# Vision tower on one core: where the low parts of the dense weights are made, how the second biases are multiplied, and how the dense expert's products are ordered

## The edit

`LOW_STEP` is cut from four steps to two, so six of the eight low parts (products and copies) stand behind `begin_sums` in the TensorE stream, beside the attention's token rows, instead of four. The second biases, an fp32 product of 40 rows (`gates_t` by `b2_wide`), become one fp32r product of 120 stacked rows: gates high, high and low, against biases high, low and high; `b2` is loaded 20 times in place of 5, ScalarE rounds it, and one VectorE operation with a column of signs makes the stack. `hidden` runs one chunk further ahead of `outer`. GpSimd clears the bias buffers (now in `att_prod`) behind the token sums, and its first weight split waits for the first `h_split`.

```diff
@@ -88,6 +88,7 @@
         ident = sb("ident", [P, P])
         minus_half = sb("minus_half", [P, 16])
+        group_sign = sb("group_sign", [P, 1])
         minus_ident = sb("minus_ident", [P, P], F32R)
         iota8i = sb("iota8i", [P, E], mybir.dt.int32)
         iota8 = sb("iota8", [P, E])
@@ -217,8 +218,10 @@
         gt = sb("gt", [P, 10, T])
         top_at = sb("top_at", [P, T, E], U32)
         gates = sb("gates", [P, T, E])
-        gates_t = sb("gates_t", [T * E, P])
-        b2_wide = sb("b2_wide", [T * E, T, C])
+        GROUP = T * E
+        gates_t = sb("gates_t", [3 * GROUP, P], F32R)
+        b2_wide = sb("b2_wide", [3 * GROUP, T, C], F32R)
+        gates_wide = sb("gates_wide", [P, 3, GROUP], F32R)
         choice = sb("choice", [P, 2, T, E])
         chosen = sb("chosen", [P, T + 1, E])
         later = sb("later", [P, E, E])
@@ -353,6 +356,10 @@
         att_minus_made = sem("att_minus_made")
         b2_cleared = sem("b2_cleared")
         b2_loaded = sem("b2_loaded")
+        b2_high_done = sem("b2_high_done")
+        b2_split = sem("b2_split")
+        gates_split = sem("gates_split")
+        sign_made = sem("sign_made")
         w_hi_done = sem("w_hi_done")
         w_lo_done = sem("w_lo_done")
         hidden_done = sem("hidden_done")
@@ -395,7 +402,7 @@
         GATT = GKV_STEP[NW - 1] + 1
         CLASSO = GATT + 2
         SPLIT0 = NT + 2
-        LOW_STEP = (41, 44, 45, 46)
+        LOW_STEP = (41, 44)
         STEPS = CLASSO + 6
         def extras(s):
@@ -512,6 +519,7 @@
                                      att_s[:, 1, i].rearrange("p h j -> p j h").unsqueeze(3).broadcast_to(
                                          [P, T, H16, DK]), ALU.mult)
+        b2_raw, b2_middle = att_prod[0:3 * GROUP, 1], att_prod[0:3 * GROUP, 2]
         token_i = att_prod[:, 0, 2:T, :].rearrange("p k c -> p (k c)")[:, 0:TOK].bitcast(mybir.dt.int32)
         token_no = xt_f.rearrange("p k t -> p (k t)")[:, 0:TOK]
@@ -608,7 +616,9 @@
             load_weights(1, E - 1, first=True)
             sp.wait_ge(b2_cleared, 1)
             for i in range(T):
-                sp.dma_start(b2_wide[i * E:(i + 1) * E, i, :], b2).then_inc(b2_loaded, 16)
+                for dst, g in ((b2_raw, 0), (b2_raw, 1), (b2_raw, 2), (b2_middle, 1)):
+                    at = g * GROUP + i * E
+                    sp.dma_start(dst[at:at + E, i, :], b2).then_inc(b2_loaded, 16)
             x_of_block = x_rows[0:SPARE].rearrange("(b a p) c -> b p a c", a=2, p=P)
             def load_tokens(b, u):
@@ -775,12 +785,12 @@
                     act.wait_ge(shifted, NW + 1)
                     nc.scalar.activation(gscore[:, 2], gscore[:, 1], ACT.Exp).then_inc(exp_done, 1)
-            copy_low(4)
-            copy_low(5)
+            for j in range(len(LOW_STEP), 5):
+                copy_low(j)
             act.wait_ge(shifted, NW + 2)
             nc.scalar.activation(att_s[:, 2], att_s[:, 1], ACT.Exp).then_inc(exp_done, 1)
-            copy_low(6)
-            copy_low(7)
+            for j in range(5, J):
+                copy_low(j)
             def normalise(n):
                 i = ATT_ORDER[n]
@@ -909,6 +919,9 @@
             for j in range(J):
                 relu(j)
                 split_high(1, 1, j)
+                if j == 4:
+                    act.wait_ge(b2_loaded, 16 * 4 * T)
+                    nc.scalar.activation(b2_wide[:], b2_raw, ACT.Copy).then_inc(b2_high_done, 1)
             tokens_high(0, 0)
             for j in range(2):
                 block_relu(1, E - 1, j)
@@ -1302,15 +1315,17 @@
                 last.then_inc(ranked, 1)
             hidden(0)
-            for j in range(1, J):
-                hidden(j)
-                if j == 1:
-                    rank_tokens()
-                outer(j - 1)
-                if j == 3:
-                    pe.wait_ge(gates_done, 1)
+            hidden(1)
+            rank_tokens()
+            for j in range(2, J + 1):
+                if j < J:
+                    hidden(j)
+                outer(j - 2)
+                if j == 4:
+                    pe.wait_ge(gates_split, 1)
                     pe.wait_ge(rows_found, 1)
-                    nc.tensor.transpose(psum[0:T * E, GATE_BANK, 0:P], gates.rearrange("p t e -> p (t e)"), ident[:]
+                    nc.tensor.transpose(psum[0:3 * GROUP, GATE_BANK, 0:P],
+                                        gates_wide.rearrange("p g n -> p (g n)").bitcast(F32), ident[:]
                                         ).then_inc(gates_turned, 1)
             pe.wait_ge(gates_t_copied, 1)
             turn_tokens(0, 0)
@@ -1351,7 +1366,7 @@
             def beside(n):
                 if n == 2:
-                    pe.wait_ge(b2_loaded, 16 * T)
+                    pe.wait_ge(b2_split, 1)
                     pe.wait_ge(dense_added, T - 2)
                     second_bias(0)
                 if n == J + 4:
@@ -1425,6 +1440,11 @@
             link(nc.gpsimd.tensor_copy(late_no[:, 0], late_i[:]))
             link(nc.gpsimd.iota(slot_i[:], pattern=[[P, 4]], base=0, channel_multiplier=1))
             nc.gpsimd.tensor_copy(slot_no[:], slot_i[:]).then_inc(late_made, 1)
+            link(nc.gpsimd.memset(group_sign[:], 1.0))
+            link(nc.gpsimd.affine_select(out=group_sign[:], in_=group_sign[:], compare_op=ALU.is_gt, fill=-1.0, base=GROUP,
+                                         pattern=[[0, 1]], channel_multiplier=-1))
+            nc.gpsimd.affine_select(out=group_sign[:], in_=group_sign[:], compare_op=ALU.is_gt, fill=1.0, base=2 * GROUP,
+                                    pattern=[[0, 1]], channel_multiplier=-1).then_inc(sign_made, 1)
             nc.gpsimd.iota(iota8i[:], pattern=[[1, E]], base=0, channel_multiplier=0).then_inc(consts_made, 1)
             pool.wait_ge(consts_made, 1)
             nc.gpsimd.tensor_copy(iota8[:], iota8i[:]).then_inc(consts_made, 1)
@@ -1531,8 +1551,9 @@
                                         ALU.mult).then_inc(att_minus_made, 1)
             pool.wait_ge(h1_done, T)
             link(nc.gpsimd.tensor_copy(h1[:, :, ID], spare[:]))
-            nc.gpsimd.memset(chosen[:, T, :], 0.0)
-            nc.gpsimd.memset(b2_wide[:], 0.0).then_inc(b2_cleared, 1)
+            pool.wait_ge(values_summed, T)
+            link(nc.gpsimd.memset(att_prod[0:3 * GROUP, 1:3], 0.0))
+            nc.gpsimd.memset(chosen[:, T, :], 0.0).then_inc(b2_cleared, 1)
             for b in range(BANKS):
                 cut = slice(2 * b, min(2 * b + 2, T))
                 nc.gpsimd.tensor_copy(acc[:, cut, :], h1[:, cut, 0:C]).then_inc(acc_ready, 1)
@@ -1543,6 +1564,7 @@
                 pool.wait_ge(w_hi_done, J * k + j + 1)
                 nc.gpsimd.tensor_tensor(lo(u), raw, hi(u).bitcast(F32), ALU.subtract).then_inc(pool_lo_done, 1)
+            pool.wait_ge(h_split, 1)
             split_low(1, 1, 0)
             pool.wait_ge(rows_found, 1)
             pool.wait_ge(x_cleared, 16)
@@ -2038,6 +2060,12 @@
                                          ALU.mult))
                 settle()
                 V.tensor_tensor(gates[:], g8[:, 0], g8[:, 5], ALU.add).then_inc(gates_done, 1)
+                dve.wait_ge(gates_done, 1)
+                all_gates = gates.rearrange("p t e -> p (t e)")
+                link(V.tensor_copy(gates_wide[:, 0:2], all_gates.unsqueeze(1).broadcast_to([P, 2, GROUP])))
+                settle()
+                V.tensor_tensor(gates_wide[:, 2], all_gates, gates_wide[:, 0].bitcast(F32), ALU.subtract
+                                ).then_inc(gates_split, 1)
             def find_rows():
@@ -2260,11 +2288,15 @@
             split_hidden(4)
             find_last()
             dve.wait_ge(gates_turned, 1)
-            V.tensor_copy(gates_t[:], psum[0:T * E, GATE_BANK, 0:P]).then_inc(gates_t_copied, 1)
+            V.tensor_copy(gates_t[:], psum[0:3 * GROUP, GATE_BANK, 0:P]).then_inc(gates_t_copied, 1)
             first_low(1, 1, signal=False)
             split_hidden(5)
             first_low(2, 1)
             split_hidden(6)
+            dve.wait_ge(b2_high_done, 1)
+            dve.wait_ge(sign_made, 1)
+            V.scalar_tensor_tensor(out=b2_wide[:], in0=b2_wide[:].bitcast(F32), scalar=group_sign[0:3 * GROUP, 0:1],
+                                   in1=b2_middle, op0=ALU.mult, op1=ALU.add).then_inc(b2_split, 1)
             first_low(3, 1)
             split_hidden(7)
             first_low(5, 2)
```

## What the kernel has to compute

```python
h = tokens(x)                       # 14x14 convolution, local and global attention: (128, 5, 256)
h = layernorm(h + attention(h))
gate = softmax(h @ Wg + bg)         # 8 experts
hid = relu(einsum('btc,ech->bteh', h, W1) + b1)
expert = einsum('bteh,ehc->btec', hid, W2) + b2
top_s, top_i = top_k(gate, 2);  p = softmax(top_s)
h = layernorm(h + sum(expert[top_i] * p))
```

## Baseline

| what | value |
|---|---|
| time, median of 3 | 369.75 us (369.74 to 370.52) |
| the profiled execution | 372.01 us, span 370.0 us, granted TensorE clock 0.991 |
| TensorE matmul (PE) | 346.0 us busy (94%), 2303 instructions |
| VectorE (DVE) | 268.1 us (72%), 591 instructions |
| ScalarE (ACT) | 186.2 us (50%), 474 instructions |
| GpSimd (POOL) | 164.6 us (44%), 209 instructions |
| chain that ended last, by engine | PE 61%; DVE 24%; issue 6%; ACT 4%; POOL 4% |

### Profiler output for the unedited kernel

How to read it: one execution, slowest core, us unless ns; L and a number is a source line. 1 busy time by engine, 2 the same in 40 slices (tenths; PEclk the granted TensorE clock), 3 DMA queues, 4 the chain that set the end, 5 groups by cost and what they waited for, 6 DMA issues and landing times.

```text
span 370.0 us, 6973 instructions
## 1 busy us (share of the span) xinstructions
PE 346.0 (94%) x2303; PEld 306.1 (83%) x2303; DVE 268.1 (72%) x591; ACT 186.2 (50%) x474; POOL 164.6 (44%) x209
## 2 busy tenths in 40 slices
PE   8899999999999999998898797999999999999895
PEld 8798998989898988986555465899998999999784
DVE  1832363778658674767994998867698999997966
ACT  1565655555555555553644321441434777676531
POOL 4542236653744556668300000644643343446743
PEclk9999999999999999999999998998999999999999
DMA  7980051378990000060003003001245386474222
GB/s 280 418 241 4 1 192 59 144 246 202 333 365 33 3 0 3 0 229 1 2 0 114 0 3 113 0 6 43 75 132 212 116 266 189 146 253 143 69 74 71
DMA packets 30334, 44.21 MB, mean 119 GB/s; under 512 B 3824, under 2 KB 25056, under 8 KB 30304
## 3 DMA queue, kind: packets, MB, share of 16 engines
q1 hardware_dynamic: 29344, 41.18, 33.9%
q0 software_dynamic: 960, 2.64, 2.3%
HBM read 33.78 MB, written 10.04 MB: 118 GB/s over the span
## 4 chain that ended last, share of the span: by engine, by line
PE 61%; DVE 24%; issue 6%; ACT 4%; POOL 4%; DVEq 0%; ACTq 0%; POOLq 0%
PE psum L1089 15%; PE psum L1004 15%; PE psum L1227 4%; PE psum L988 4%; PE psum L1267 4%; PE psum L1252 4%; PE psum L931 3%; DVE h_hi L2141 3%; PE psum L1213 3%; PE psum L1041 3%; DVE h_lo L2143 3%; DVE att_raw L1750 2%; DVE w_lo L2126 1%; PE psum L1146 1%; DVE att_prod L1756 1%
## 5 line engine op out<-in xcount | busy, mean ns | idle before, releaser
L1641 DVE TENSOR_TENSOR patch_lo<-psum,patch_hi 126x384 fp32r<-126x384 f32 x72 | 31.9, 485 | 56.8 <-ACT patch_hi L679 56.7
L1004 PE MATMUL psum<-conv_hi,patch_hi 126*128 126x258 f32 x180 | 54.0, 300 | 0.0
L1544 POOL TENSOR_TENSOR w_lo<-w_raw,w_hi 128x512 fp32r<-128x512 f32 x23 | 32.7, 1422 | 45.7 <-ACT w_hi L836 45.6
L1004 PE MATMUL psum<-conv_lo,patch_hi 126*128 126x258 f32 x180 | 51.2, 284 | 0.0
L1004 PE MATMUL psum<-conv_hi,patch_lo 126*128 126x258 f32 x180 | 50.8, 282 | 0.0
L1443 POOL TENSOR_TENSOR redsum<-redsum,cen 128x258 f32<-128x258 f32 x32 | 23.7, 741 | 58.0 <-ACT cen L689 57.8
L1433 POOL TENSOR_TENSOR rs<-ve,minus_half 128x1 f32<-128x1 f32 x15 | 13.0, 869 | 60.4 <-DVE ve L1657 60.2
L1004 PEld LDWEIGHTS psum<-conv_hi,patch_lo 126*128 126x128 f32 x180 | 34.2, 190 | 0.0
L1004 PEld LDWEIGHTS psum<-conv_lo,patch_hi 126*128 126x128 f32 x180 | 34.1, 190 | 0.0
L1004 PEld LDWEIGHTS psum<-conv_hi,patch_hi 126*128 126x128 f32 x180 | 34.1, 189 | 0.0
L718 ACT ACTIVATE kv<-psum 128x512 f32<-128x512 f32 x36 | 21.5, 598 | 24.6 <-PE psum L1089 24.6
(11 more groups left out here) (338 smaller groups left out, 1022.8 us busy)
## 6 DMA issues: line engine op xcount, KB each, us to landing
w_raw<-in_L_ffn_W_dram SPq DMA_DIRECT2D x14, 1024.0 KB, 5.3
lines<-in_x_dram SPq DMA_DIRECT2D x6, 1764.0 KB, 9.1
x_rows<-zeros SPq DMA_DIRECT2D x1, 3770.0 KB, 21.6
y_rows<-zeros SPq DMA_DIRECT2D x1, 3072.0 KB, 23.3
x_block<-x_rows SPq DMA_DIRECT2D x6, 260.0 KB, 4.6
y_rows<-y_block SPq DMA_DIRECT2D x4, 256.0 KB, 6.0
out_dram<-h SPq DMA_DIRECT2D x5, 128.0 KB, 1.7
conv_raw<-in_L_tok_conv_w_dram SPq DMA_DIRECT2D x1, 588.0 KB, 4.0
```

The source lines that it names most:

```text
L1004: last = nc.tensor.matmul(dst, p, w, start=(m == 0), stop=(m == len(passes) - 1))
L1544: nc.gpsimd.tensor_tensor(lo(u), raw, hi(u).bitcast(F32), ALU.subtract).then_inc(pool_lo_done, 1)
L1641: V.tensor_tensor(patch_lo[0:K, t % 2, a:b, :], psum[0:K, PATCH_BANK[(2 * t + g) % 3], 0:(b - a) * P].rearrange("p (k t) -> p k t", t=P), ...
```

## Forecast, written ahead of the run

Three stages with different limits: short TensorE and ScalarE steps to the class token, VectorE's attention rows, TensorE's dense work. 1.7 + 0.8 + 1.5 - 0.8 + 0.6 = 3.8 us gained, so 366.0 us, range 363.5 to 368.8.

## Timing with the edit

Faster: a run takes 1.1% less time than it did.

The changed kernel takes 366.24 us (median of 4, 365.67 to 367.00), the kernel before beside it 370.13 us (369.74 to 370.78). The ratio is 0.9889, 95% interval 0.9864 to 0.9914: faster by about 3.9 us, or 1.1%. The profiled execution took 367.00 us.

What follows compares the result with a forecast made beforehand.

Steps and rivals of the forecast that it cites:

- Both low products out of a gap in the chain of short steps to the class token: Ahead of the class token: both removed low products stood in the gap of the TensorE and ScalarE chain; gain 1.7 us.
- The first token sum starts at full clock: At the attention's first token sum: TensorE kept busy avoids a slower clock, cutting VectorE's 1.7 us of waits; gain 0.8 us.
- The order: In the dense expert: one more first product in hand removes the 0.8 us wait and perhaps half the slow 1.5; gain 1.5 us.
- Given back at the dense stage's end: End of dense stage: less TensorE work between the last two splits, and VectorE also makes the bias stack; loss 0.8 us.
- Cheaper bias products: In the tail: half of ten bias passes, 3.5 us busy, go, but only some stand there; gain 0.6 us.
- The strongest way to a slower time: Bias clearing, 20 loads and stack delay ranking and first block's token split; about 371.8 us, chance of slower 0.08.

## Looking back

### Why the prediction was right

The prediction said 366.0 us, the kernel takes 366.24. The main cause of the gain is shown: two low-part products of the weights no longer stand between the last projections and the class token, which shortens that stage by 1.84 us (16.56 to 14.72) in every kernel that has this part; with it alone the kernel took 368.92 us against 370.59. The second cause is the dense expert's first product made one chunk ahead, which took away TensorE's wait of 0.8 us for the first split of the hidden values into high and low parts, and the slow second product behind it; with that alone the kernel took 369.44 us against 370.59. The third part, the bias products, adds nothing to the time that can be measured: with the biases as before and the rest changed the kernel took 366.55 us (ratio 0.9900, 0.9876 to 0.9923, against 0.9889).

That the sum of 3.8 us came within 0.1 us of the measured 3.9 is in part luck. By the two profiled executions the stages behind the common start are 6.07 us shorter together: most of what goes beyond 3.8 is the end of the program, 2.38 us where 0.6 was counted. The median holds less, as the profiled execution of the kernel before had two stretches of low clock (372.01 us against a median of 370.13), which by their mean clocks other executions lacked; and the two main parts alone gave 1.7 and 1.15 us, where their terms said 2.5 and 1.5.

In what follows the gate's stage runs from the first statistics behind the token sum to the ranking product, the dense stage from there to the first product of the first gathered block, "blocks and tail" from there to the end; the bias stack is the VectorE operation that makes the 120 rows of biases. Term by term:

- *Both low products out of a gap in the chain of short steps to the class token, 1.7 us.* Right in size, 1.84 us. But only the second of them stood in the gap (196.63 us); the first ran beside ScalarE's own work, and that it cost anything is not shown.
- *The first token sum starts at full clock, 0.8 us.* Right in the profiles: with TensorE kept busy until the sum, its ten instructions take 2.17 us and not 3.70, and VectorE's waits for the sums fall from 1.7 to 0.9 us. The prediction allowed for the longer queue: the sum begins 0.70 us later behind the class token's exponential (23.07 us, before 22.37), as the low products now stand ahead of it, so 0.83 us of the 1.53 are left. But ten of 29 executions of the kernel before had a mean granted clock of 0.999 or more, so the low clock does not come in every one. Where it does not, the longer queue has nothing to give back: by an estimate from these stages the part gains 1.84 + 0.83 = 2.7 us in an execution with the low clock and 1.84 - 0.70 = 1.1 us in one without, and its median gain, 1.7 us, lies between. No trace of the kernel before at full clock shows it.
- *The order, 0.8 us of wait and half of 1.5 us of slow clock.* The mechanism is right. In the trace the dense stage got 2.08 us shorter with this part alone, in the median time 1.15 us. The stretches that clock the two kernels, TensorE's windows of before and then of after (us, busy time, granted clock, DMA share, GB/s):

```profile
228.00:232.00 4.00, 4.00 (x13) 0.65 0.00 0
249.00:251.00 2.00, 1.22 (x12) 1.00 0.00 0
251.00:254.00 3.00, 3.00 (x15) 0.55 0.00 0
```

```profile
228.00:232.00 4.00, 4.00 (x20) 1.00 0.24 84
249.00:251.00 2.00, 2.00 (x17) 1.00 0.03 8
251.00:254.00 3.00, 3.00 (x25) 1.00 0.00 1
```

TensorE's wait ahead of the token sum before, which the trace of after does not have:

```profile
PE psum L1146 <- DVE att_prod L510: 2.7, 1, 2.7
```

Before, TensorE idled 2.7 us ahead of the token sum, which runs into the first stretch, and 0.8 us ahead of the third (behind twelve ranking products of 8 to 48 columns), and ran them partly at 1.2 GHz; after, it had work in both places and stayed at 2.4. In the traces either part alone takes away its own wait and mends only its own stretch, so the low clock goes with the wait. The wait is not enough by itself: the same program before also ran at a mean clock of 1.000. What decides between the two is not shown.

- *Given back at the dense stage's end, 0.8 us, for less TensorE work between the last two splits and for the bias stack on VectorE.* The size was close: with the biases changed the stage is 28.82 us long, with them as before 27.67, so 1.15 us. The new order by itself gave nothing back: with it alone the stage is 27.76 us. Of the second reason, VectorE's own work is the smaller part. The stack takes 1.54 us when GpSimd is kept short beside it and 3.98 us when GpSimd makes its last two low parts (2.55 us) at the same time; with GpSimd's two operations cut to 8 columns the wait for the last split was gone, the stage was 27.86 us though the stack was made, and the kernel took 365.30 us. With the stack left out instead, a copy of 0.49 us took 3.44 beside the same GpSimd work, and the time was 366.12.

The Trainium skill, "SBUF — State Buffer", section "SBUF: two separate sides", says that VectorE and GpSimd share one pair of ports and that the pair is an exclusive lock, not a division of bandwidth. The traces agree: VectorE lost 2.4 us (3.98 less 1.54) beside 2.55 us of GpSimd work. On its other half, that whichever starts first keeps the lock, they are divided. With GpSimd's operations cut to 8 columns the stack began 0.08 us ahead and GpSimd's first one took 1.52 us, about the stack's own 1.54, where the second took 0.64, as the section says. With the operations at full size VectorE's operation began 0.08 us (stack) and 0.52 us (copy) before GpSimd's and still ended after both of them.

- *Cheaper bias products, 0.6 us, "only some stand in the tail".* Mis-sized, and this is the step that failed: four of five stood on the chain, each 0.63 us before; after, three are on it, each 0.12, so the products alone come to 2.2 us. Blocks and tail together are shorter by 1.34 us against the kernel with the biases as before, and by 2.38 against the kernel before. Set against the 1.15 us given back, the part comes to a gain of 0.2 us by the stages, where the sum had a loss of 0.2: both terms were short, and the errors cancel.

The strongest way to a slower time that was named, bias work holding up the ranking and the first block's tokens, did not come for the ranking: the gate's stage is 18.53 us in both. At the end of the dense stage TensorE waited 0.83 us for a split and 0.47 us for the first block's tokens, where 5.8 us in all had been named; the wait for the tokens (0.5 us) stands also in the kernel with the new order alone, which has neither the stack nor the loads.

What stays open: the stage of blocks and tail was 0.9 us shorter with low parts and order changed together and biases as before (90.44) than with either of the two alone (91.33 and 91.30), one trace of each. Nearly all of it lies at one place: ahead of one second product of the last blocks (at 342 to 347 us) TensorE waited 0.52 us for a split, where it waited 1.36 us with either part alone, 1.35 in the kernel before and 1.39 in the changed kernel. Why it was shorter there is not shown. It also hides part of what the bias products give: 1.34 us and the 0.87 of that wait make the 2.2 us that the products alone come to. GpSimd's wait for the first split does not explain it (without it the changed kernel took 366.12 us). The single parts' medians sum to 2.8 us and the two together, with GpSimd's wait, gave 4.0; their intervals allow the two to be equal but do not show it.

### What to carry to other kernels

Independent work queued in front of a step of a latency-bound chain delays the whole chain: here it cost 1.84 us. Moved beside the attention, which VectorE limits, it still held up the first product behind that stage by 0.70 us, and paid for this only because TensorE then came to that product busy and at full clock (2.17 us in place of 3.70). Less of it there might have avoided that; no run tries it. When an operation on VectorE is added, look at what GpSimd does at that moment: its length beside GpSimd work, not alone, is what the next wait sees. A cheaper operation pays by what of it stood on the chain, and what prepares it has to be charged at the tightest spot that it passes.

### What the runs showed of the hardware that was not expected

- GpSimd's two fp32 subtractions of 128x512 (2.55 us together) held up VectorE's operation beside them by 2.4 to 3.0 us: a copy of 128x640 to fp32r, 0.49 us elsewhere, took 2.86 and 3.44 us, a three-operand operation on 120x1280 took 3.98 in place of 1.54. Cut to 8 columns, GpSimd's first one was itself held up (1.52 us, the second 0.64) and VectorE's was not.
- The granted clock of one and the same program differed between executions: 0.988 to 1.000 in 29 of the kernel before, about 1.1 us of time between the two ends. Behind twelve ranking products of 8 to 48 columns and a wait of 0.8 us the next 15 products took 3.30 us in the profiled execution, in place of 1.79.
- The four bias products in fp32 (40 rows, 256 columns) that stood on the chain took 0.63 us each, the three in fp32r with 120 rows 0.12.
